# Language-model tower: the first expert and the routing per row tile inside the end of the block attention

**Trace summary.** How to read it: one execution, slowest core, us unless ns; L and a number is a source line. 1 busy time by engine, 2 the same in 40 slices (tenths; PEclk the granted TensorE clock), 3 DMA queues, 4 the chain that set the end, 5 groups by cost and what they waited for, 6 DMA issues and landing times. The chain is left out here.

```text
span 454.9 us, 7405 instructions; the slowest of 8 cores (449.6 to 454.9 us)
## 1 busy us (share of the span) xinstructions
PE 380.1 (84%) x2496; PEld 322.3 (71%) x2496; DVE 282.3 (62%) x672; ACT 234.3 (51%) x558; POOL 163.7 (36%) x130
## 2 busy tenths in 40 slices
PE   0699999795749598889899985797899959989997
PEld 0688988674537476667677774686788849879995
DVE  1755645645555868978684867786765445952434
ACT  1577775512636577776343443786556333453521
POOL 0275673101142444432210331333422100888760
PEclk9999999996958999999999999789999988989999
DMA  7900000006920004000120000791000039764001
GB/s 219 282 25 1 1 1 0 1 0 162 322 73 1 1 1 82 0 3 1 36 92 2 1 1 0 204 280 53 1 0 2 0 97 289 230 206 151 3 0 46
DMA packets 24773, 32.71 MB, mean 72 GB/s; under 512 B 4640, under 2 KB 15008, under 8 KB 24608
## 3 DMA queue, kind: packets, MB, share of 16 engines
q1 hardware_dynamic: 24208, 31.71, 23.6%
q10 hardware_dynamic: 528, 0.52, 0.6%
HBM read 31.71 MB, written 0.52 MB: 71 GB/s over the span
## 5 line engine op out<-in xcount | busy, mean ns | idle before, releaser
L785 DVE CUSTOM_DVE_ANT_0 at_Pr<-at_S_bank,all_mask 128x128 f32<-128x128 f32 (+3 forms) x64 | 30.6, 487 | 25.7 <-PE at_S_bank L627 25.6
L1417 POOL TENSOR_SCALAR ba_Pr<-ba_Pr,ba_rden 128x256 f32<-128x256 f32 (+1 forms) x32 | 25.2, 788 | 53.7 <-DVE ba_rden L1522 53.7
L959 POOL TENSOR_TENSOR bw_W_l<-bw_W_in,bw_W_h 128x1024 fp32r<-128x1024 f32 x12 | 28.5, 2376 | 41.6 <-DVE bw_W_h L955 41.6
L730 ACT ACTIVATE at_Pr<-at_Pr,at_least 128x128 f32<-128x128 f32 (+3 forms) x64 | 36.0, 563 | 9.7 <-DVE at_least L785 9.3
L170 POOL TENSOR_TENSOR tok_E_l<-all_H,tok_E_h 128x512 fp32r<-128x512 f32 x16 | 20.8, 1302 | 42.5 <-ACT tok_E_h L300 21.4
L1474 ACT ACTIVATE ba_Pr<-ba_Pr,ba_least 128x256 f32<-128x256 f32 (+1 forms) x32 | 19.7, 616 | 24.3 <-DVE ba_least L1512 24.1
L1609 POOL TENSOR_TENSOR ew_W_l<-ew_W_in,ew_W_h 128x2048 fp32r<-128x2048 f32 x6 | 27.6, 4605 | 8.2 <-ACT ew_W_h L1599 8.2
L633 PE MATMUL at_T_bank<-all_ident,at_Pr 128*128 128x128 f32 x160 | 28.8, 280 | 1.0 <-DVE at_PT L791 0.6
L1614 POOL TENSOR_TENSOR ew_Wd_l<-ew_Wd_in,ew_Wd_h 128x1024 fp32r<-128x1024 f32 x7 | 17.4, 2480 | 29.2 <-ACT ew_Wd_h L1604 29.2
L627 PE MATMUL at_S_bank<-at_K_s,at_Q_s 128*128 128x128 f32 (+3 forms) x64 | 24.5, 394 | 1.7 <-DVE at_least L785 1.6
L1512 DVE CUSTOM_DVE_ANT_0 ba_Pr<-ba_S_bank,sm_mask 128x256 f32<-128x256 f32 (+1 forms) x32 | 17.7, 553 | 10.8 <-PE ba_S_bank L75 10.5
(11 more groups left out here) (301 smaller groups left out, 1381.1 us busy)
## 6 DMA issues: line engine op xcount, KB each, us to landing
bw_W_in<-in_blk_w SPq DMA_DIRECT2D x6, 1024.0 KB, 14.5
bw_W_in<-in_blk_wo SPq DMA_DIRECT2D x8, 512.0 KB, 10.1
ew_W_in<-in_wg SPq DMA_DIRECT2D x8, 512.0 KB, 7.7
ew_W_in<-in_wu SPq DMA_DIRECT2D x8, 512.0 KB, 9.4
ew_Wd_in<-in_wd SPq DMA_DIRECT2D x8, 512.0 KB, 9.5
tok_W_in<-in_tok_w SPq DMA_DIRECT2D x1, 1536.0 KB, 14.2
aw_W_in<-in_attn_w SPq DMA_DIRECT2D x1, 1280.0 KB, 13.0
all_H<-in_pos SPq DMA_DIRECT2D x4, 256.0 KB, 8.0
```

Of the source, the lines that this page charges most:

```text
L730: act.activation(Pr[s % NP][:, 0:n], Pr[s % NP][:, 0:n], ACT.Exp, bias=least[:, one], scale=-1.0, accum_out=den[:, j % 2, h:h + 1])\
L785: dve.tensor_tensor_reduce(out=Pr[s % NP][:, 0:n], in0=S_bank[s % 2][:, 0:n], in1=mask[:, SEQ - n:SEQ], scale=-SCALE, scalar=-MASKED, op0= ...
L959: pool.tensor_tensor(self.piece(self.W_l, i), self.piece(self.W_in, i), self.piece(self.W_h, i).bitcast(F32), ALU.subtract).then_inc(self. ...
L1417: pool.tensor_scalar(Pr[w % NP][:, 0:n], Pr[w % NP][:, 0:n], rden[:, one], 1.0, ALU.mult, ALU.mult).then_inc(p_norm, 1)
```

**Old kernel.**

| what | value |
|---|---|
| median of 3 runs | 458.13 us (456.93 to 459.39) |
| profiled execution, its own time | 456.98 us |
| its span on the slowest core (6) | 454.9 us |
| spans of all cores | 449.6 to 454.9 us |
| TensorE matmul busy | 380.1 us (84%) |
| VectorE busy | 282.3 us (62%) |
| ScalarE busy | 234.3 us (51%) |
| GpSimd busy | 163.7 us (36%) |
| mean granted TensorE clock, core 6 | 0.947 |

**Task.**

```python
# the last block; x: rows of width D=512, H=16 heads, E=8 experts, I=256, TOPK=2
o = o.transpose(0, 2, 1, 3).reshape(B, S, H * DH) @ wo
x1 = res + o
h2 = rmsnorm(x1, ln2_w)
t = h2.reshape(-1, D)
logits = t.astype(jnp.float32) @ router_w
sig = jax.nn.sigmoid(logits)
_, topi = jax.lax.top_k(sig + router_bias, TOPK)
aff = jnp.take_along_axis(sig, topi, axis=-1)
aff = aff / jnp.sum(aff, axis=-1, keepdims=True)
combine = jnp.zeros((T, E), jnp.float32).at[jnp.arange(T)[:, None], topi].set(aff)
gate = jnp.einsum('td,edi->tei', t, wg)
up = jnp.einsum('td,edi->tei', t, wu)
act = jax.nn.silu(gate) * up
moe = jnp.einsum('te,tei,eid->td', combine.astype(t.dtype), act, wd)
return x1 + moe.reshape(B, S, D)
```

**Modification.**

- The split normalised rows `X_h`, `X_l` now lie in dead query weights (`both`), the normalised rows in dead raw weights. Each row tile's norm, transposes and split are made by itself inside `block_attend`: tile 0's at pipeline slots 24 to 28, tile 1's after the last slot.
- Expert 0's gate and up, and the routing, are made inside `block_attend` for each row tile with the rows stationary and the weights moving, so that their result lies rows by columns; its activation is made per row tile, and expert 0's hidden values are turned by four transposes between the halves of expert 1's up product.
- Experts 1 and 2 get places inside the output weights (`place_in`), and their loads wait until those heads are dead. Expert 1's high parts are made by ScalarE at pipeline slots 32 and 34, its low parts by GpSimd after the attention's last normalisation. Experts 3 and 4 get new places; experts 3 to 7 are loaded from the start of `experts`.
- In `experts`, ScalarE makes the routing's exponential first, then expert 0's activation and expert 2's high parts; the selection on VectorE now follows expert 1's activation.

The diff, cut to its core:

```diff
+        both = blk.W_h[:, 0].rearrange("p t n -> p (t n)")
+        self.X_h, self.X_l = (both[:, bass.ts(i, DT * OWN)].rearrange("p (d n) -> p d n", d=DT) for i in range(2))
+        self.XN = [blk.W_in[:, 0, t] for t in range(SLOTS)]
...
+    SQUARE, NORM, TURN_ROWS, LEFT = OUT + HQ, OUT + HQ + 1, OUT + HQ + 3, OUT + HQ + 4
+    UPPER_NEXT = (U, U + 2)
...
+        places = [(0, 4), (6, 10)]
+        dead = [HQ + raws + ew.place_in(own, raws, his) for raws, his in places]
...
+            for e, used in enumerate(dead):
+                sp.wait_ge(wo_done, used)
+                ew.load(sp, e + 1)
...
+            ew.lower(pool, 1)
+            ew.lower_down(pool, 1)
...
+            def turn_rows(t):
+                pe.wait_ge(normed, t + 1)
+                for d in range(DT):
+                    mm = pe.transpose(Y_bank[t][:, bass.ts(d, P)], XN[t][:, bass.ts(d, P)], ident[:])
+                mm.then_inc(x_done, 1)
+            def route(t, d):
+                w = bass.ts(t, P)
+                product(pe, L_bank[:, bass.ts(t, EXPERTS)], (X_h[:, d, w], X_l[:, d, w]), (ew.Wr_h[:, d], ew.Wr_l[:, d]), d == 0, d == DT - 1)
+            def first_expert(t, d):
+                _, W_h, W_l = ew.W[0]
+                w, flat = bass.ts(t, P), lambda x: x[:, d].rearrange("p n i -> p (n i)")
+                product(pe, first_banks[t][:], (X_h[:, d, w], X_l[:, d, w]), (flat(W_h), flat(W_l)), d == 0, d == DT - 1)
...
+                if s == TURN_ROWS:
+                    turn_rows(0)
...
+            pe.wait_ge(s_masked, U)
+            pe.wait_ge(pt_lo, U)
+            pe.wait_ge(ew.lo, 1)
+            pe.wait_ge(ew.wr_lo, 1)
+            pe.wait_ge(x_lo, 1)
+            for d in range(DT):
+                first_expert(0, d)
+            turn_rows(1)
+            for d in range(DT):
+                route(0, d)
+            pe.wait_ge(x_lo, 2)
+            for d in range(DT):
+                first_expert(1, d)
+                route(1, d)
...
+                if s == SQUARE:
+                    invert_rows(0)
+                if s == TURN_ROWS:
+                    turned_rows(0)
+                if s == UPPER_NEXT[0]:
+                    act.wait_ge(wo_done, HQ + places[0][1] + DT)
+                    ew.upper(act, 1)
+                if s == UPPER_NEXT[1]:
+                    act.wait_ge(wo_done, HQ + places[1][1])
+                    ew.upper_down(act, 1)
+            def invert_rows(t):
+                one = slice(t, t + 1)
                 act.wait_ge(added, t + 1)
                 act.wait_ge(ew.squared, t)
-                act.activation(ew.unused[:], own.X[:, t], ACT.Square, accum_out=ew.ssx[:, t:t + 1]).then_inc(ew.squared, 1)
-            act.wait_ge(ew.squared, SLOTS)
-            act.activation(ew.log[:], ew.ssx[:], ACT.Ln, bias=eps[:, 1:2], scale=1.0 / D).then_inc(ew.log_ok, 1)
-            act.wait_ge(ew.log_ok, 1)
-            act.activation(ew.rstd[:], ew.log[:], ACT.Exp, scale=-0.5).then_inc(ew.rstd_ok, 1)
+                act.activation(ew.unused[:], own.X[:, t], ACT.Square, accum_out=ew.ssx[:, one]).then_inc(ew.squared, 1)
+                act.wait_ge(ew.squared, t + 1)
+                act.activation(ew.log[:, one], ew.ssx[:, one], ACT.Ln, bias=eps[:, 1:2], scale=1.0 / D).then_inc(ew.log_ok, 1)
+                act.wait_ge(ew.log_ok, t + 1)
+                act.activation(ew.rstd[:, one], ew.log[:, one], ACT.Exp, scale=-0.5).then_inc(ew.rstd_ok, 1)
+            def turned_rows(t):
+                act.wait_ge(x_done, t + 1)
+                act.copy(X_h[:, :, bass.ts(t, P)], Y_bank[t][:].rearrange("p (d n) -> p d n", d=DT)).then_inc(x_hi, 1)
+            slots(slot)
+            invert_rows(1)
+            turned_rows(1)
...
+                if s == NORM:
+                    norm_rows(0)
+                if s == LEFT:
+                    rows_left(0)
+            def norm_rows(t):
+                dve.wait_ge(ew.tabs_in, 64)
+                dve.wait_ge(ew.rstd_ok, t + 1)
+                dve.scalar_tensor_tensor(out=XN[t], in0=own.X[:, t], scalar=ew.rstd[:, t:t + 1], in1=ew.ln2[:], op0=ALU.mult, op1=ALU.mult).then_inc(normed, 1)
+            def rows_left(t):
+                dve.wait_ge(x_hi, t + 1)
+                w = bass.ts(t, P)
+                dve.tensor_tensor(X_l[:, :, w], Y_bank[t][:].rearrange("p (d n) -> p d n", d=DT), X_h[:, :, w].bitcast(F32), ALU.subtract).then_inc(x_lo, 1)
             slots(slot)
+            norm_rows(1)
+            rows_left(1)
+    return first_banks, L_bank
...
+    def place_in(self, own, raws, his):
+        n = DT + EXPERT_WIDTH // P
+        for places, first, count in ((self.W, 0, DT), (self.Wd, DT, n - DT)):
+            heads = lambda x, at: x[:, at + first:at + first + count]
+            shaped = lambda x: x.rearrange("p t (n i) -> p t n i", n=2) if places is self.W else x
+            places.append(tuple(shaped(heads(x, at)) for x, at in ((own.Wo_in, raws), (own.Wo_h, his), (own.Wo_l, raws))))
+        return n
...
-            for e in range(1, E):
+            for e in range(3, E):
...
-            ew.lower_down(pool, 1)
...
+                if e == 2:
+                    pe.wait_ge(acted, T)
                 for n, (bank, done, free) in enumerate(((G_bank, g_done, gated), (U_bank, u_done, acted))):
-                    pe.wait_ge(free, max(e - 1, 0))
+                    if e >= 2:
+                        pe.wait_ge(free, e - 1 + FEWER)
                     for x in range(IT):
                         c, to = bass.ts(x, P), bank[b]
...
+                        if e == 1 and done is u_done and x == 0:
+                            turn_first_hidden()
                     mm.then_inc(done, 1)
+            def turn_first_hidden():
+                for t in range(T):
+                    pe.wait_ge(acted, t + 1)
+                    for x in range(IT):
+                        mm = pe.transpose(A_bank[:, bass.ds(x * OWN + t * P, P)], hidden[:, bass.ds(t * I + x * P, P)], ident[:])
+                mm.then_inc(h_turned, 1)
...
-            pe.wait_ge(x_lo, T)
-            for e in range(E):
+            for e in range(1, E):
                 gate_up(e)
-                if e == 0:
-                    route()
-                if e >= 1:
-                    down(e - 1)
-            pe.wait_ge(gated, LAST)
+                down(e - 1)
+            pe.wait_ge(gated, LAST + FEWER)
...
+            act.activation(grow[:].rearrange("p t e -> p (t e)"), logits[:, 0:T * E], ACT.Exp, scale=-1.0).then_inc(grown, 1)
+            act.preload_act_table(ACT.Silu)
             for t in range(T):
-                act.wait_ge(x_done, t + 1)
-                act.copy(X_h[:, :, bass.ts(t, P)], X_bank[t][:].rearrange("p (d n) -> p d n", d=DT)).then_inc(x_hi, 1)
-            for e in range(E):
-                if e < 2:
-                    act.preload_act_table(ACT.Silu)
-                act.wait_ge(g_done, e + 1)
-                act.wait_ge(acted, e)
+                act.activation(gate[:, bass.ts(t, I)], first_banks[t][:, 0:I], ACT.Silu).then_inc(gated, 1)
+            ew.upper(act, 2)
+            ew.upper_down(act, 2)
+            for e in range(1, E):
+                act.wait_ge(g_done, e)
+                act.wait_ge(acted, e + FEWER)
                 act.activation(gate[:], G_bank[e % 2][:], ACT.Silu).then_inc(gated, 1)
+                if e == 1:
+                    act.wait_ge(h_turned, 1)
+                    act.copy(flat(A_h[0]), A_bank[:]).then_inc(a_hi, 1)
                 for i, part in enumerate(parts_of(e)):
-                    act.wait_ge(acted, e + i + 1)
+                    act.wait_ge(acted, e + FEWER + i + 1)
                     if i == 0:
                         act.wait_ge(y_done, T * max(e - 1, 0))
-                    act.copy(A_h[e % 2][:].rearrange("p i n -> p (i n)")[:, part], hidden[:, part]).then_inc(a_hi, 1)
-                if e == 0:
-                    act.preload_act_table_set(LN_AND_EXP)
-                    act.wait_ge(l_done, 1)
-                    act.activation(grow[:].rearrange("p t e -> p (t e)"), L_bank[:, 0:T * E], ACT.Exp, scale=-1.0).then_inc(grown, 1)
-                if e == 0:
-                    ew.upper_down(act, 1)
+                    act.copy(flat(A_h[e % 2])[:, part], hidden[:, part]).then_inc(a_hi, 1)
                 if e + 2 < E:
                     ew.upper(act, e + 2)
                     ew.upper_down(act, e + 2)
...
-            ew.split(dve, 1)
-            for e in range(E + 1):
+            for t in range(T):
+                dve.wait_ge(gated, t + 1)
+                dve.tensor_tensor(hidden[:, bass.ts(t, I)], first_banks[t][:, I:2 * I], gate[:, bass.ts(t, I)], ALU.mult).then_inc(acted, 1)
+            for t in range(T):
+                dve.tensor_tensor(own.H[:, t], own.H[:, t], own.X[:, t], ALU.add).then_inc(based, 1)
+            dve.wait_ge(a_hi, 1)
+            dve.tensor_tensor(flat(A_l[0]), A_bank[:], flat(A_h[0]).bitcast(F32), ALU.subtract).then_inc(a_lo, 1)
```

(50 more changed lines are left out.)

**Effect.** New time over old: 0.9967, so close to no change.

| | before | after |
|---|---|---|
| median of 20 runs | 458.03 us (455.98 to 459.97) | 455.99 us (454.35 to 459.53) |
| ratio | | 0.9967, 95% interval 0.9952 to 0.9982 |
| profiled execution, its own time | 456.98 us | 456.31 us |
| its span on the slowest core | 454.9 us (core 6) | 454.5 us (core 4) |
| spans of all cores | 449.6 to 454.9 us | 446.8 to 454.5 us |

What follows compares the result with a forecast made beforehand. TensorE was taken to bound this stretch except in a hole; the second expert comes 6 us earlier, a new 4 us wait takes part, and 4.5 us reach the end: 458.1 - 4.5 = 453.6 us, range 449.5 to 457.5.

Steps and rivals of the forecast that it cites:

- The hole at the end of the attention: TensorE's 6 us gap between attention and first expert product: would be filled, second expert starting near 377, 6 us earlier.
- A new wait of 4 us at the second down projection: Last stage: projection ready near 393, starting near 397, because selection beside GpSimd's subtractions (386 to 396) delays its bank.
- Such a wait costs clock, about as now: At the second down projection: clock loss about as before (0.83 in 400:410), fourth expert starting near 400.
- the way to the other side: Last attention slots: late early load costs ScalarE 3 us, later selection, half clock 4 us more; about 461 us; slower 0.09.
- The transposes of slot 0's rows: Inside the attention, among slot 1's heads: 0.6 us of transposes added to TensorE's work.

**Why the prediction was right in direction and wrong in size.**

The main cause of the outcome: the change moved the expert selection on VectorE to just where GpSimd subtracts the weights of experts 2 and 3, and TensorE now needs its result there. That takes back most of what the change wins: from the attention's last addition to the last accumulation the median core takes 82.98 us before, 81.36 after, and 73.32 with the selection out of the way. With the selection and the two row additions put ahead of those subtractions, and nothing else changed, the kernel took 448.01 us instead of 455.99; with the subtractions left out and the selection in its place, 447.69 us.

- The hole at the end of the attention: the prediction said that it would be filled and that the second expert would start 6 us earlier. Right: it starts 9.6 us after the attention's last addition instead of 16.8, 7.2 us earlier, at full clock. One reading in this step was wrong, and nothing came of it. The prediction took the second expert of the kernel before, at 383.11 us, to have waited for its weights; they had been split at 382.80, and TensorE came straight from the routing products, with no idle time.
- A new wait of 4 us at the second down projection, because the selection would run about 386 to 396 beside GpSimd's subtractions. The mechanism was right, and this is the first term that was mis-sized. Counted from the attention's last addition, which the prediction had near 366.9 us and the changed kernel's slowest core made at 369.26, TensorE was ready at 25.0 us, 1.1 us earlier than forecast, and the selection ended at 30.0 us, 0.9 us later (11.4 us long, not 10). TensorE stood 6.0 us. Each microsecond that the second expert had gained beyond the forecast went into this wait, since the end of it was set by VectorE.
- "Such a wait costs clock, about as now": this is the second term that was mis-sized, and the larger one. The prediction left 3 us for the second down projection. Its 12 products took 5.25 us at a granted clock of 0.50, against 2.83 us for the same number at full clock. So the wait and its clock cost 8.4 us in all. Counted from the attention's last addition, the fourth expert was forecast at 33.1 us and started at 36.2; 0.9 of these 3.1 us are the later end of the selection, 2.2 the half clock.
- Nor was there as much to set against it. The prediction read waits and clock of the kernel before on its slowest core. There the clock fell behind the 1.99 us wait for the fourth expert's weights too, and from the fourth expert's start to the fifth's it took 10.1 us. On six of the eight cores it did not fall, and this took 8.6 us; in the changed kernel it takes 8.6 to 8.7 us. From the last addition to the last accumulation the slowest core took 85.38 us, where the median core took 82.98. Read on the median core this stretch gained 1.6 us; on the slowest cores of the two profiles, 3.4, and there the last addition itself came 2.9 us later (369.26 against 366.32), where 0.6 had been forecast.
- The sum, 4.5 us to 453.6, was measured as 2.0 us to 455.99. The range, 449.5 to 457.5, held the time, but less than half of the forecast gain came. The step that failed is the price of the new wait: 4 us, with clock lost about as before, was forecast; 6.0 us of standing and 2.4 us of half clock were measured.
- The load of expert 1's weights, feared as the way to the other side with 3 us in the last attention slots: in the profile of the changed kernel ScalarE waited for it up to 1.59 us, and nothing came of it. From VectorE's last scores to the last addition it is 12.8 to 12.9 us on all cores, as before (12.8). But in other kernels with the same early loads the wait was longer on single cores and did cost: with the selection and the additions moved, one core waited 3.39 us, and its stretch took 14.7 us. So the danger was real, and smaller than feared. The transposes of slot 0's rows, put among slot 1's heads, cost 0.4 us there (37.1 us before, 37.5 after on seven of the eight cores, from slot 1's first to its last scores); 0.6 had been counted.
- The change's two halves: the weights of experts 1 and 2 loaded early, alone, gave 455.38 us, as much as the whole. That the first expert by row tiles pays once the selection is out of GpSimd's way is read from the traces: with the early weights alone the hole stays, TensorE has no idle time of over 0.12 us behind it, and the stretch takes 80.80 us, against 73.32. No run combined the early weights with a moved selection and left the first expert where it was.

By the Trainium skill (SBUF — State Buffer, Who interferes with whom), a VectorE instruction with two SBUF inputs contends with a GpSimd instruction that reads SBUF, and whoever issues second "fully blocks" until the other's instruction is done. The traces agree: a 128x16 addition of 0.17 us took 4.24 us and ended 0.03 us behind GpSimd's 4.61 us subtraction. By the same section `tensor_reduce` never contends on this chip, and that agrees with the 128x128 reduction that took 0.29 us while GpSimd's subtraction ran (in the kernel with the early weights alone). The prediction had seen the mechanism in the trace, and drew too small a price from it.

What stays open is the attention of the cores that ended last. Core 4 of the changed kernel took 83.9 us from the first scores to the last addition, where the median is 80.7. Its ScalarE stood for expert 0's weights, and TensorE with it; the wait is in brackets:

```profile
313.65 1.90 ACT L1692 CAST ew_W_h<-ew_W_in 128x2048 fp32r<-128x2048 f32 x1 [2.61 <-DMA ew_Wd_in<-in_wd]
```

In the kernel before, the same operation waited 0.43 us on the slowest core (the first of these two lines), but 2.48 us on core 1 (the second):

```profile
312.13 1.91 ACT L1599 CAST ew_W_h<-ew_W_in 128x2048 fp32r<-128x2048 f32 x1 [0.43 <-DMA ew_Wd_in<-in_wd]
```

```profile
311.69 1.90 ACT L1599 CAST ew_W_h<-ew_W_in 128x2048 fp32r<-128x2048 f32 x1 [2.48 <-DMA ew_Wd_in<-in_wd]
```

Core 1 then had the longest attention of the kernel before, 82.1 us where the median is 80.0. So this wait comes without the change too, on one core of eight there and on two here (2.61 us on core 4, 2.68 us on core 6). Whether the change makes it more frequent stays open: no run tried it.

**What to carry to other kernels.**

When work moves earlier, ask what VectorE will then do beside GpSimd: in these traces a two-input operation on SBUF data that comes behind the start of a GpSimd subtraction ends only when that has ended, so a chain of dependent 0.2 us operations next to 4.6 us subtractions is priced by the number of subtractions it meets, here 11.4 us for 3.0. Put such a chain where GpSimd is idle (in the changed kernel VectorE and GpSimd both were from 374.2 to 380.7 us), and look at what the move pushes into the held stretch: with the selection moved, two forgotten additions still held back 6 of the 8 us (454.09 against 448.01 us). Read the gain on the median core as well as on the slowest: the slowest one's waits are partly its own.

**What the runs showed of the hardware that was not expected.**

- Not every VectorE operation is held. Beside GpSimd's subtractions the reciprocal of 128x16 (0.25 us) and the reduction (0.29 us) ran at once, and so did accumulations that read one input from PSUM (1.40 us for two at 405.01 in the kernel before, with GpSimd at work from 404.49 to 407.33); additions, comparisons and the products of two SBUF inputs were held, and so was the addition of a constant with one input, 2.38 us for 128x16.
- With GpSimd's subtractions back to back, one held operation gets through at each of their ends, and the next is held by the one that has already begun (390.64 behind 390.24, 394.92 behind 394.80). GpSimd pays a little too: 2.88 us for a 128x1024 subtraction instead of 2.35 us.
- TensorE's clock fell with no idle time just before. In the kernel before, 24 routing products of 8 columns ran back to back from 380.51 to 383.11, and the products behind them went from a spacing of 0.12 us to 0.21 us, half clock (1.2 GHz), at 384.64, until 388.04:

```profile
382.66 0.25 PE L75 MATMUL ex_L_bank<-ew_Wr_h,ex_X_h 128*128 128x8 f32 x1
...
384.50 0.34 PE L75 MATMUL ex_G_bank<-ex_X_h,ew_W_h 128*128 128x256 f32 x1
...
384.64 0.42 PE L73 MATMUL ex_G_bank<-ex_X_h,ew_W_l 128*128 128x256 f32 x1
...
388.04 0.28 PE L74 MATMUL ex_U_bank<-ex_X_l,ew_W_h 128*128 128x256 f32 x1
```

The clock fell there on seven of the eight cores. In the changed kernel slot 0's twelve routing products still lie back to back (372.59 to 373.82) and slot 1's between products of 512 columns, and the granted clock is 1.00 throughout 372 to 396. But the routing products alone do not decide it. With only the early weights, the same 24 in the same place were followed by half clock on three cores and by full clock on five. And in the three kernels made from the changed one (the selection moved, the additions moved as well, and the subtractions left out), the clock fell some 6 us after the last addition, in the middle of this work, on 5 of 24 cores, and the second expert started 11.2 to 12.4 us after the addition instead of 9.6. No run took the cause apart.
